# Attention over pairs of query tiles, with weights laid out by the host

### What does this kernel compute?

```python
# x (1, 2048, 256), W_K, W_Q, W_V (16, 128, 256), W_O (256, 2048), factors (8, 256, 256), bias (256,)
def attn(x, W_K, W_Q, W_V, W_O):
    k = einsum('ihd,bpd->biph', W_K, x)
    q = einsum('ihd,bpd->biph', W_Q, x)
    v = einsum('ihd,bpd->biph', W_V, x)
    scores = einsum('biph,biqh->biqp', k, q)
    mask = tril(ones((pos, pos)))
    masked = scores * mask - 1e10 * (1.0 - mask)
    a = softmax(masked / sqrt(128), axis=-1)
    z = einsum('biqp,biph->biqh', a, v)
    z_flat = transpose(z, (0, 2, 1, 3)).reshape(b, pos, -1)
    return einsum('df,bqf->bqd', W_O, z_flat)

def ffn(x, factors, bias):
    return einsum('btd,rde->bte', x, factors) / sqrt(8) + bias

x = x + attn(layernorm(x), W_K, W_Q, W_V, W_O)
x = x + ffn(layernorm(x), factors, bias)
```

### What does the change do?

Slots are numbered by one number from 0 to 255. The host hands over the weights as one array, W_Q, W_K and W_V already turned, with all four of a head side by side; the transposes of weights on TensorE are gone. A head's weights are scaled in place on ScalarE, rounded there, and their low parts are made on GpSimd, two heads ahead. Tiles are taken in groups of four: a pair of neighbouring long tiles and a pair of neighbouring short ones, in turn. The values product of a pair runs over 256 columns (128 in the last block, which only one tile of the pair sees); that of the long pair is cut in three over slots 6, 7 and 8 after the group's first, that of the short pair is in slot 9, and the outputs are in slots 9 and 10. VectorE takes z out of PSUM for a pair at a time. The buffers of transposed probabilities hold eight tiles and not four. The eight factors are loaded one by one into two buffers, and the later rows are kept in the place of xt.

```diff
-    ORDER = [t for i in (6, 7, 0, 1, 2, 3, 5, 4) for t in (QT - 1 - i, i)]
-    PIECES = [("max", 0), ("spread", 0), ("wqk", 0), ("k", 0), ("q", 0), ("k", 1), ("wvo", 0), ("q", 1)]
+    WIDE = [(9, 8), (15, 14), (13, 12), (11, 10)]
+    NARROW = [(6, 7), (0, 1), (2, 3), (4, 5)]
+    ORDER = [t for a in range(4) for t in (WIDE[a][0], NARROW[a][0], WIDE[a][1], NARROW[a][1])]
+    PV_WIDE, PV_NARROW, OUT_WIDE, OUT_NARROW = (6, 7, 8), 9, 9, 10
+    PLAN = {0: ("k", 0), 1: ("q", 0), 2: ("k", 1), 3: ("q", 1), 4: ("max", 0), 5: ("k", 2), 6: ("spread", 0), 7: ("q", 2),
+            9: ("k", 3), 11: ("q", 3), 12: ("v", 0), 13: ("v", 1), 14: ("v", 2), 15: ("v", 3)}
+    AMAX_SLOT, WQKV_SLOT, WO_SLOT, LOAD_SLOT = 3, 8, 10, 13
...
 # TensorE
-                elif what in ("wqk", "wvo"):
-                    for b in range(4):
-                        last = nc.tensor.transpose(m_ps[:, b * P:(b + 1) * P],
-                                                   w_raw[:, 2 * (what == "wvo") + b // 2, (b % 2) * P:(b % 2 + 1) * P],
-                                                   ident32[:, :])
...
-                for b in (range(0, n // 2), range(n // 2, n))[part]:
-                    mm(z_ps[:, 0:P], v_hi[:, hp, b, :], pt_hi[:, pt, b, :], start=(b == 0), stop=False)
-                    mm(z_ps[:, 0:P], v_hi[:, hp, b, :], pt_lo[:, pt, b, :], start=False, stop=False)
-                    last = mm(z_ps[:, 0:P], v_lo[:, hp, b, :], pt_hi[:, pt, b, :], start=False, stop=(b == n - 1))
+                for i in range(a, b):
+                    if i < upper:
+                        to, by = z_ps[:, 0:2 * P], lambda m: m[:, buf, i, :, :].rearrange("p i q -> p (i q)")
+                    else:
+                        to, by = z_ps[:, top_i * P:(top_i + 1) * P], lambda m: m[:, buf, i, top_i, :]
+                    mm(to, v_hi[:, hp, i, :], by(hi), start=(i == 0), stop=False)
+                    mm(to, v_hi[:, hp, i, :], by(lo), start=False, stop=False)
+                    last = mm(to, v_lo[:, hp, i, :], by(hi), start=False, stop=(i == n - 1))
...
+            def slot(g):
+                if exists(g):
+                    scores(g)
...
+                if planned(g):
+                    make(planned(g))
+                q, d = (g - OUT_WIDE) // 4, (g - OUT_WIDE) % 4
+                if q >= 0 and d == 0 and q < GROUPS:
+                    output(q, 0)
+                q, d = (g - OUT_NARROW) // 4, (g - OUT_NARROW) % 4
+                if q >= 0 and d == 0 and q < GROUPS:
+                    output(q, 1)
+                for part, lag in enumerate(PV_WIDE):
+                    q = (g - lag) // 4
+                    if g >= lag and (g - lag) % 4 == 0 and q < GROUPS:
+                        values(q, 0, *wide_cuts(q)[part])
+                q = (g - PV_NARROW) // 4
+                if g >= PV_NARROW and (g - PV_NARROW) % 4 == 0 and q < GROUPS:
+                    values(q, 1, 0, blocks(narrow_pair(q)))
...
 # ScalarE, at slot 8 (wo_hi_half at slot 10), two heads ahead
+            def wqkv_hi_half(head):
+                act.wait_ge(piece_lo_done, lo_count(("spread", 0, head)))
+                for m in range(3):
+                    nc.scalar.mul(w_raw[:, head % 2, m, :], w_raw[:, head % 2, m, :], w_scale[:, m:m + 1]).then_inc(wqkv_scaled, 1)
+                act.wait_ge(wqkv_scaled, 3 * (head + 1))
+                nc.scalar.copy(w_hi[:, head % 2, :, :], w_raw[:, head % 2, 0:3, :]).then_inc(wqkv_hi_ready, 1)
...
 # GpSimd
+            def wqkv_lo_half(head):
+                pool.wait_ge(wqkv_hi_ready, head + 1)
+                nc.gpsimd.tensor_tensor(out=w_lo[:, head % 2, :, :], in0=w_raw[:, head % 2, 0:3, :], in1=w_hi[:, head % 2, :, :],
+                                        op=ALU.subtract).then_inc(wqkv_lo_ready, 1)
...
 # VectorE
+            def z_halves(q, narrow):
+                count, pair = pv_count(q, narrow), (narrow_pair if narrow else wide_pair)(q)
+                down = z_down(pair)
+                dve.wait_ge(pv_done, count)
+                v.tensor_scalar(z_hi[:, narrow, :], z_ps[:, 0:2 * P], down, None, ALU.mult).then_inc(z_hi_ready, 1)
+                dve.wait_ge(z_hi_ready, count)
+                v.scalar_tensor_tensor(z_lo[:, narrow, :], z_ps[:, 0:2 * P], down, z_hi[:, narrow, :],
+                                       ALU.mult, ALU.subtract).then_inc(z_lo_ready, 1)
...
 # the host
+    turned = [np.transpose(np.asarray(inputs[f"L0_attn_W_{m}"]), (0, 2, 1)).reshape(H, D // P, P, Dh).transpose(0, 2, 1, 3).reshape(H, P, D)
+              for m in "QKV"]
+    turned.append(np.asarray(w_o).reshape(D, H, Dh).transpose(1, 2, 0))
```

More of the change, by code:

```diff
@@ L1 @@
-from contextlib import ExitStack
+import itertools
 import numpy as np
@@ L6 @@
 from concourse import mybir
+from contextlib import ExitStack
 ALU = mybir.AluOpType
@@ L61, in preln_attention_ffn @@
[L61 to L85, removed]
@@ L130, in is_slot @@
[L130 to L151, removed]
@@ L155, in preln_attention_ffn @@
[L155 to L166, removed]
+    assert Dh == P and D == 2 * P and QT == 16 and H >= 4 and NC == 4
+    WIDE = [(9, 8), (15, 14), (13, 12), (11, 10)]
+    NARROW = [(6, 7), (0, 1), (2, 3), (4, 5)]
@@ new lines, in preln_attention_ffn, with tile_of, head_of, exists @@
+    ORDER = [t for a in range(4) for t in (WIDE[a][0], NARROW[a][0], WIDE[a][1], NARROW[a][1])]
+    NG = H * QT
+    GROUPS = NG // 4
+    PV_WIDE, PV_NARROW, OUT_WIDE, OUT_NARROW = (6, 7, 8), 9, 9, 10
+    LAST = 4 * (GROUPS - 1) + OUT_NARROW
+    LAG_HI = 1
+    def tile_of(g):
+        return ORDER[g % QT]
+    def head_of(g):
+        return g // QT
+    def exists(g):
+        return 0 <= g < NG
+    def par(g):
+        return g % 2
+    def wide_pair(q):
+        return WIDE[q % 4]
+    def narrow_pair(q):
+        return NARROW[q % 4]
@@ new lines, in preln_attention_ffn, with planned @@
+    SLOT0 = [("max", 0, 1), ("v", 0, 0), ("v", 1, 0), ("spread", 0, 1), ("v", 2, 0), ("v", 3, 0)]
+    def planned(g):
+        if g % QT not in PLAN or not exists(g):
+            return None
+        what, c = PLAN[g % QT]
+        target = head_of(g) + (2 if what in ("max", "spread") else 1)
+        return (what, c, target) if target < H else None
+    SEQUENCE = PROLOGUE + SLOT0 + [planned(g) for g in range(NG) if planned(g)]
+    NUMBER = {piece: n for n, piece in enumerate(SEQUENCE)}
+    ROUNDED = list(itertools.accumulate(piece[0] in "kqv" for piece in SEQUENCE))
@@ new lines, in lo_count, with hi_count, weights_slot, n_banks @@
+    def lo_count(piece):
+        return NUMBER[piece] + 1
+    def hi_count(piece):
+        return ROUNDED[NUMBER[piece]]
+    def weights_slot(g, slot):
+        return exists(g) and g % QT == slot and head_of(g) + 2 < H
+    S_BANKS = NC + 1
+    S_BASE = {1: 4, 2: 3, 3: 0, 4: 0}
+    def n_banks(g):
+        return -(-(tile_of(g) + 1) // TPC)
+    def s_base(g):
+        return S_BASE[n_banks(g)]
+    def s_free_after(g, bank):
+        for f in range(g - 1, max(g - QT, -1), -1):
+            if s_base(f) <= bank < s_base(f) + n_banks(f):
+                return f
@@ new lines, in slot_columns, with wide_cuts @@
+    def slot_columns(g):
+        t = tile_of(g)
+        n = 3 * (t + 1) * P
+        what = PLAN.get(g % QT, ("", 0))[0]
+        n += {"k": 6 * BANK, "q": 6 * BANK, "v": 6 * BANK}.get(what, 0)
+        return n + (6 * D if (g - OUT_WIDE) % 4 == 0 or (g - OUT_NARROW) % 4 == 0 else 0)
+    def wide_cuts(q):
+        n = blocks(wide_pair(q))
+        base = [slot_columns(4 * q + d) for d in PV_WIDE]
+        cost = lambda a, b: sum(3 * (2 * P if i < n - 1 else P) for i in range(a, b))
+        cuts = [(i, j) for i in range(1, n) for j in range(i, n)]
+        i, j = min(cuts, key=lambda c: max(base[0] + cost(0, c[0]), base[1] + cost(c[0], c[1]), base[2] + cost(c[1], n)))
+        return [(0, i), (i, j), (j, n)]
@@ L168, in preln_attention_ffn, with ln2_group, ffn_step_of @@
+    G_LAST = NG - QT
+    FINAL = [t for a in range(4) for t in WIDE[a] + NARROW[a]]
+    LN2_PART = 4
+    def ln2_group(g):
+        a = g - G_LAST - OUT_NARROW
+        return a // 4 if a >= 0 and a % 4 == 0 and a // 4 < 3 else None
+    def ffn_step_of(g):
+        i = g - G_LAST - OUT_NARROW - 1
+        return i if 0 <= i < FFN_IN_SLOTS else None
+    FFN_IN_SLOTS = LAST - G_LAST - OUT_NARROW
     with ExitStack() as ctx:
@@ L343, in load_weights, with load_factor @@
             def load_weights(head):
[L344 to L347, removed]
+                sp.dma_start(w_raw[:, head % 2, :, :], w_all[head]).then_inc(w_loaded[head % 2], 16)
+            def load_factor(r):
+                sp.dma_start(f_part[:, r % 2, :, :], f_dram[:, r, :, :]).then_inc(f_loaded[r % 2], 16)
             for c in range(NC):
@@ L352, in _ @@
                 sp.dma_start(acc[:, c * TPC:(c + 1) * TPC, :], x_dram[:, c * TPC:(c + 1) * TPC, :]).then_inc(x_loaded[c], 16)
[L353 to L356, removed]
             load_weights(1)
[L359 to L371, removed]
```

(170 more changed lines are left out.)

652 lines of the change are left out of this document (249 added, 403 removed).

### What does the profiler show before the change?

The page is one execution under the profiler, slowest core; times in us unless marked ns, Lnnn a source line. Parts: engine busy times, 40 slices in busy tenths (PEclk is TensorE's granted clock), DMA queues, the critical chain, the costliest instruction groups (busy, mean ns, idle before and its releaser), DMA issues.

```text
span 1179.7 us, 31438 instructions
## 1 busy us (share of the span) xinstructions
PE 1130.7 (96%) x12104; PEld 839.8 (71%) x12104; DVE 923.1 (78%) x2568; ACT 749.6 (64%) x1068; POOL 607.4 (51%) x327
## 2 busy tenths in 40 slices
PE   6799999999999999999999999999999999999786
PEld 4468777776867768687777777777777867667555
DVE  6578878787877878788787878878787877877786
ACT  3466767666676666667666666667666666666562
POOL 4145755555545545455555554545455554545543
PEclk9899999999999999999999999999999999999989
DMA  5178788787897878787787978789887878868753
GB/s 183 29 125 146 139 146 141 136 142 123 147 137 143 136 141 145 129 141 140 146 140 140 147 138 140 132 142 150 136 144 139 139 130 150 137 119 139 127 100 105
DMA packets 591475, 159.50 MB, mean 135 GB/s; under 512 B 574816, under 2 KB 591328, under 8 KB 591328
## 3 DMA queue, kind: packets, MB, share of 16 engines
q1 hardware_dynamic: 591328, 157.49, 76.3%
HBM read 12.71 MB, written 2.10 MB: 13 GB/s over the span
## 4 chain that ended last, share of the span: by engine, by line
PE 87%; DVE 4%; POOL 3%; ACT 2%; DMA 2%; issue 1%; SPq 0%; ACTq 0%; DVEq 0%; POOLq 0%
PE m_ps L460 13%; PE z_ps L542 10%; PE z_ps L543 9%; PE z_ps L544 9%; PE s_ps L594 9%; PE s_ps L595 9%; PE s_ps L596 9%; PE m_ps L469 7%; PE o_ps L612 2%; PE o_ps L613 2%; PE o_ps L614 2%; POOL p_lo L423 2%; DMA pt_lo<-p_lo 1%; PE s_ps L600 1%; PE m_ps L452 1%
## 5 line engine op out<-in xcount | busy, mean ns | idle before, releaser
L423 POOL TENSOR_TENSOR p_lo<-prob,p_hi 128x1280 f16<-128x1280 f32 (+15 forms) x256 | 573.3, 2254 | 539.3 <-ACT p_hi L720 300.7
L729 ACT ACTIVATE prob<-s_ps,exp_bias,c_score 128x1280 f32<-128x1280 f32 (+15 forms) x256 | 322.7, 1260 | 145.8 <-POOL p_lo L423 123.4
L542 PE MATMUL z_ps<-pt_hi,v_hi 128*128 128x128 f16 x2176 | 389.9, 219 | 16.0 <-DVE z_lo L952 9.8
L544 PE MATMUL z_ps<-pt_hi,v_lo 128*128 128x128 f16 x2176 | 389.9, 219 | 0.0
L543 PE MATMUL z_ps<-pt_lo,v_hi 128*128 128x128 f16 x2176 | 389.9, 219 | 0.0
L720 ACT CAST p_hi<-prob 128x1280 f16<-128x1280 f32 (+15 forms) x256 | 279.9, 1093 | 13.6 <-DMA pt_hi<-p_hi 12.5
L542 PEld LDWEIGHTS z_ps<-pt_hi,v_hi 128*128 128x128 f16 x2176 | 212.9, 98 | 36.2 <-issue 20.1
L594 PE MATMUL s_ps<-k_hi,q_hi 128*128 128x512 f16 (+3 forms) x640 | 223.5, 349 | 4.7 <-ACT prob L729 3.1
L543 PEld LDWEIGHTS z_ps<-pt_lo,v_hi 128*128 128x128 f16 x2176 | 212.8, 98 | 15.4
L595 PE MATMUL s_ps<-k_lo,q_hi 128*128 128x512 f16 (+3 forms) x640 | 223.3, 349 | 0.0
L596 PE MATMUL s_ps<-k_hi,q_lo 128*128 128x512 f16 (+3 forms) x640 | 220.8, 349 | 0.0
(11 more groups left out here) (139 smaller groups left out, 1785.4 us busy)
## 6 DMA issues: line engine op xcount, KB each, us to landing
pt_hi<-p_hi SPq DMA_TRANSPOSE x256, 3.6
pt_lo<-p_lo SPq DMA_TRANSPOSE x256, 3.6
acc<-in_L_attn_x SPq DMA_DIRECT2D x4, 512.0 KB, 5.7
w_raw<-in_L_attn_W_Q SPq DMA_DIRECT2D x16, 128.0 KB, 2.3
w_raw<-in_L_attn_W_K SPq DMA_DIRECT2D x16, 128.0 KB, 2.2
w_raw<-in_L_attn_W_V SPq DMA_DIRECT2D x16, 128.0 KB, 2.2
w_raw<-in_L_attn_W_O SPq DMA_DIRECT2D x16, 128.0 KB, 2.7
f_raw<-in_L_ffn_factors SPq DMA_DIRECT2D x1, 2048.0 KB, 11.8
```

Of the source, the lines that this page charges most:

```text
L423: nc.gpsimd.tensor_tensor(out=p_lo[:, pp, 0:w], in0=prob[:, pp, 0:w], in1=p_hi[:, pp, 0:w], op=ALU.subtract).then_inc(p_lo_ready, 1)
L542: mm(z_ps[:, 0:P], v_hi[:, hp, b, :], pt_hi[:, pt, b, :], start=(b == 0), stop=False)
L544: last = mm(z_ps[:, 0:P], v_lo[:, hp, b, :], pt_hi[:, pt, b, :], start=False, stop=(b == n - 1))
L729: nc.scalar.activation(prob[:, pp, 0:w], s_ps[:, :, :].rearrange("p b n -> p (b n)")[:, b0 * BANK:b0 * BANK + w], ACT.Exp, bias=exp_bias[: ...
```

### What were the times without the change?

| | before |
|---|---|
| median of 3 runs | 1179.95 us (1179.44 to 1180.17) |
| the profiled execution | 1181.76 us, its span 1179.7 us |
| TensorE matmul busy | 1130.7 us (96%) |
| TensorE weight load busy | 839.8 us (71%) |
| VectorE busy | 923.1 us (78%) |
| ScalarE busy | 749.6 us (64%) |
| GpSimd busy | 607.4 us (51%) |
| DMA queue 1, share of 16 engines | 76.3% |
| chain that ended last | TensorE 87%, VectorE 4%, GpSimd 3% |

### What did the forecast say?

The prediction took TensorE, by time between matmul starts, to bound the kernel: 1180 us, less 14 for transposes and 3 for fewer matmuls, plus 3 for start and end, gives 1166 us; 1157 to 1177 us eight times in ten.

### What happened to the run time?

The edit cost 1.8% of the run time.

The changed kernel takes 1201.01 us (1200.87 to 1201.70 in four runs) against 1180.06 us before on the same chip: ratio 1.0178, 95% interval 1.0160 to 1.0196. The change makes the kernel slower by 21 us; 1166 us was predicted.

The account below looks back on a forecast made before the run.

Parts of the forecast that it names:

- I put 3 us for this: Start and behind the last scores: values starting at slot 6 in place of 4 were to add 3 us.
- only the last 80 us show real idle time: TensorE before the change: busy all 200 us of one stretch, but 58.3 of the last 80 us.
- 14 us for the transposes: TensorE, all 16 heads: dropping eight fp32 weight transposes per head, 110 ns each, was to save 14.1 us.
- 3 us for the wider products: Values products on TensorE: 3,072 fewer matmuls were to save about 1 ns each, 3 us.
- nearly all on TensorE's path: Weight transposes in 16 heads: nearly all of their 14.1 us was to come off the kernel's time.
- 200 busy of 200 us: TensorE in the 200 us stretch: matmuls busy throughout at full clock, so it bounds the kernel there.
- The spare time of engines: ScalarE and GpSimd, slots 8 and 10: some 2 us a head each of weight work, with 67 and 92 us to spare.
- The way to the other side: Strongest case for slower: TensorE held up 0.5 us in each of 64 groups, 32 us, about 1197 us; chance of slower 0.09.
- the piece that was to cover the drain: A projection in the slot of z's drain, except in the last head; that wait cost 9.8 us before.

### Why was the prediction wrong?

**The main cause is the start, up to the second head, which takes 20.2 us more; all the rest together changed by about nothing.** The way to the first scores takes 43.1 us in place of 39.4, and the first head 91.5 in place of 74.9. TensorE's busy time in that head is about the same (68.9 against 68.4 us), so the loss is idle time. The largest part is one load. The weights of the third head are issued by SyncE behind four tiles' transposes, at 75.9 us; VectorE needs them for their maxima in its slot 3, stands for 10.9 us, and TensorE stands 10.1 us behind it. With that load alone issued three slots earlier the kernel took 1191.2 us in place of 1201.0, and the first head 81.3 us in place of 91.5.

**So the first step that failed is "I put 3 us for this".** The prediction put 3 us on the start and the end together, for values products that begin at slot 6 in place of 4. The start alone cost 20.2 us, and 9.9 of them come from a queue that the prediction did not walk through. It also read that only the last 80 us show real idle time, from two stretches that left the start out. In the kernel before, TensorE was busy for 26.6 of the 39.4 us up to the first scores, and for 68.4 of the 74.9 us of the first head: 19.3 us of idle time, in the stretch where the loss then came.

**What is left of the start is read from waits, not tested.** TensorE waits 6.3 us for the low part of the first weights; the like wait was 2.2 us before. Their high part is ready at 16.2 us, GpSimd takes up the low part at 17.9 us, behind two chunks of x, and needs 1.6 us for it. TensorE waits 4.4 us in slot 0, where the scales of the second head's weights are made between the v pieces, and the values products start two slots later. The start also has a lower mean granted clock: 0.80 where it was 0.91 up to the first scores, and 0.87 where it was 0.98 over the first head; with the early load it was 0.92 there.

**The saving of work was right.** The prediction took 14 us for the transposes and 3 us for the wider products, over all 16 heads. In heads 1 to 14 TensorE was busy 17.6 us less, and over the whole span 14.6 us less. The wider products alone, priced by putting 128 columns back in two other orders of the kernel, are worth 5.2 and 4.2 us, a little more than the 3 us.

**The second step that failed is "nearly all on TensorE's path".** In heads 1 to 14 the time went from 959.8 to 960.3 us: TensorE's idle time rose from 5.3 to 23.4 us and took the saving back. The prediction read 200 busy of 200 us before as a bound that stays. The new order puts the two tiny products for the weights' scales, which share a bank with the k and q pieces, behind the longest tiles and right ahead of the shortest; 19.1 of the 23.4 us are listed as waits for VectorE's reads of them. This chain isn't all of it. With the early load, and with the scales of heads 2 to 15 left out, heads 1 to 14 took 950.2 us and not 959.7. Of that, 3.3 us is TensorE work left out, VectorE had 36 us less to do, and the waits for z and for exponentials rose from 3.4 to 16.6 us.

**Changes of order that kept all work found no way around.** With the two tiny products ahead of the longest tiles' scores the kernel took 1236 us, against 1201. With the k and q pieces moved apart, on top of the early load, it took 1208 us, and with the maxima of the weights taken a head earlier as well 1192 us, against 1191 with the early load alone. In the last of these no wait for the scales was left in heads 1 to 14, and they still took 962.3 us, with waits for k pieces, z and exponentials. Each of these orders also had a fault of its own: small VectorE steps that lasted as long as a GpSimd instruction beside them, or maxima too near to their use. So the scale chain is where the waits were, and it isn't shown that the saving comes back when it goes; how much a good order could keep stays open.

**The spare time of engines was the wrong measure.** The prediction let the new work on ScalarE and GpSimd pass because they had 67 and 92 us to spare in 200. What mattered is the order in each queue: VectorE, busy for 153 of 200 us, made TensorE wait in the trace, where five short steps stood behind a row maximum of 2.3 us.

**The way to the other side had the time but not the cause.** It gave about 1197 us (1198 by its own sum), and that it came so near is luck. It was to be a pair's late drain of z and weight work ahead of an exponential, 0.5 us in each of 64 groups. In heads 1 to 14 the waits for z are 2.2 us and those for exponentials 1.8 us, so the piece that was to cover the drain did. In the last head, where the prediction saw no cover, the waits for z fell from 8.5 to 2.3 us and the time by 9.2 us, and 8.6 us came back behind the last scores.

### What carries over to other kernels?

Walk the first round of each queue by itself: a load issued behind work that itself waits for earlier slots can stop an engine that asks for it a slot too early, which cost 9.9 us here. When a rewrite takes work off an engine that is always busy, look for every short chain through another engine whose next use stands one slot later, and ask what covers it there; a mean busy share does not show it. When such a chain is moved, look at what else stands at its new place: in three orders tried here the wait turned up elsewhere. Compare two traces by splitting them at the same event of each round, before any list of waits is read.

### What did the runs show of the hardware?

A small VectorE instruction on four columns in SBUF lasted as long as the GpSimd instruction that ran beside it. The bit operation on 128x4 (a tensor_scalar) took 0.17 us at its shortest, and 3.30 us when GpSimd had begun a subtraction of 2048 columns 0.8 us earlier. It ended at 733.06 us, GpSimd's instruction at 733.04 us, and the transpose that waits for that subtraction was issued at 733.06 us. The same kind of operation read from PSUM took 0.15 us beside the same subtraction. With the scale steps moved into such subtractions, 16 bit operations cost 43.2 us of VectorE, and the kernel took 1236.4 us in place of 1201.0.

It depended on where the two met. In the kernel with the pieces moved and the maxima a head earlier, another tensor_scalar on four columns took 2.42 us where a subtraction of 1152 columns, 2.38 us long, began within 0.01 us of it. It took 0.23 us where the subtraction began 0.3 us after it.

The Trainium skill, page "SBUF — State Buffer", section "Who interferes with whom", says that VectorE in its two-port modes, which tensor_scalar can enter when its operands meet their conditions, and GpSimd contend for one pair of ports, and that whoever issues first has it for the whole instruction while the other fully blocks. By that rule a blocked VectorE instruction does not end before GpSimd's, and the trace agrees, with 733.06 against 733.04 us.
